# Experts of a two-layer block: x and y tiles for all pairs, six pairs of weight slots, down weights issued by ACT

## The chip, the cores and the metric

One core of a Trainium2 chip runs one program. The metric is device time in microseconds, the median of several runs. The change lies in the last of the program's stages.

## What is computed

The block is a convolutional attention layer, then a second attention layer with feed-forward, then a mixture of experts over 8 x 1024 tokens of 192 channels. Only the routed experts matter here: 32 experts, each taking up to 48 tokens (`CAPACITY`), with 464 inner channels.

```
xb = x[token_buf].reshape(E, CAP, H)              # gather: 48 tokens of each of 32 experts
gu = jnp.einsum('ech,ehf->ecf', xb, W_gate_up)    # 192 -> 2 x 464
g, u = jnp.split(gu, 2, axis=-1)
inter = jax.nn.silu(g) * u
yb = jnp.einsum('eci,eih->ech', inter, W_down)    # 464 -> 192
yb = yb * w_buf.reshape(E, CAP, 1)                # times the token's gate
routed = zeros.at[token_buf].add(yb)              # scatter-add
```

## The kernel before

`hybrid_block` calls the stages one after another; `experts_phase` is the last. A stage before it has written, in HBM, the normalised tokens with their gates (`z_gates`), the tokens chosen by each expert (`slots`), and all other terms of the output (`result`).

Two experts are a pair: their 48 rows lie at partitions 0 to 47 and 64 to 111 of an x tile, so that both go through TensorE side by side. Eight experts are a group; four pairs have their own x, y and weight slots (`PAIR_SLOTS`), and the 16 pairs go round these slots in four groups, the middle two in a hardware loop. The `Progress` objects count what each engine has finished.

- SP loads the slot numbers, the identity and then, expert by expert, the gate and up weights (`w_in`, L2197) and the down weights (`w_out`, L2200). From the second group on, it waits before the first until the input product that used the slot is done, before the second until the output product is.
- GpSimd clears the unused rows between the two experts (L2229), gathers the rows of x by an indirect DMA (L2215), eight experts at once at the start and the others two by two, each after y of the pair that had the x tile before. Scatters (L2224) add y to the output in HBM, one behind another: each waits for the last one to land, as two experts may hold the same token. On GpSimd's queue the two gathers of pair m+4 stand ahead of the two scatters of pair m.
- TensorE goes, for pair n: turn x of pair n+1 (L2256), input products of pair n (L2269), turn the inner values of pair n-1 (L2278), output products of pair n-2 (L2289).
- ACT copies the turned x (L2319), takes silu (L2324) and copies the turned inner values (L2330). VectorE makes the row numbers, multiplies silu with up (L2362) and multiplies the output with the gate (`weigh`, L2373), where it waits until the scatter that last read the y tile has landed.

In HBM a row of the gate and up weights is 928 numbers and a row of the down weights 192. Partition p of `w_in` takes channels p and 96 + p, which is two pieces of 3712 bytes, and partition p of `w_out` takes inner channels p, 116 + p, 232 + p and 348 + p, which is four pieces of 768 bytes.

Of the kernel before, what the change touches and what calls it, by code (L numbers as in the profile page):

```python
# [7 lines left out]
ALU = mybir.AluOpType  # L8
ACT = mybir.ActivationFunctionType
# [416 lines left out]
C = 192  # L426
# [1690 lines left out]
def experts_phase(nc, d, z_gates, slots, result):  # L2117

    SLOTS = 8
    PAIR_SLOTS = SLOTS // 2  # L2120
    GROUPS = EXPERTS // SLOTS
    SIDE_AT = P // 2
    BOTH = SIDE_AT + CAPACITY
    with ExitStack() as ctx:
# [8 lines left out]
        def per_pair(label, items=1):  # L2133
            return Progress(sem(label), [1] * (items * PAIR_SLOTS))

# [12 lines left out]
        y = [sb(f"y{n}", [BOTH, C]) for n in range(PAIR_SLOTS)]  # L2148
# [6 lines left out]
        x_cleared = sem("x_cleared")  # L2155
        w_loaded = [sem(f"w_loaded{n}") for n in range(SLOTS)]
        gathered = [sem(f"gathered{n}") for n in range(PAIR_SLOTS)]
        scattered = sem("scattered")
        pe_turn = sem("pe_turn")
        x_turned = per_pair("x_turned")  # L2160
        x_t_ready = per_pair("x_t_ready")
        in_made = per_pair("in_made")
        silu_ready = per_pair("silu_ready")
        inter_ready = per_pair("inter_ready")
        inter_turned = per_pair("inter_turned")
        inter_t_ready = per_pair("inter_t_ready")
        out_made = per_pair("out_made")
        y_ready = per_pair("y_ready", 2)

        def scattered_after(g, k):  # L2170

            return g * (16 * SLOTS) + 16 * (k + 1)
# [4 lines left out]
        def in_loop(engine, group):  # L2177

            group(0, True, False)
            with engine.Fori(1, GROUPS - 1) as g:  # L2180
                group(g, False, False)
            group(GROUPS - 1, False, True)

        with nc.Block() as block:
            @block.sync
            def _(sp):
                sp.dma_start(sums[:, :, :], slots.rearrange("k (c e) -> c k e", e=EXPERTS)).then_inc(sums_loaded, 16)
                sp.dma_start(ident[:, :], d["ident"]).then_inc(ident_loaded, 16)  # L2188

                def load_weights(g, k, first):  # L2190
                    expert = bass.ds(g * SLOTS + k, 1)
                    in_at = d["w_gate_up"][expert, :, :].rearrange("e (c p) f -> (e p) c f", p=CHUNK)
                    out_at = d["w_out"][expert, :, :].rearrange("e (k p) c -> (e p) k c", p=INNER_CHUNK)
                    if not first:

                        sp.wait_ge(in_made.sem, in_made.after(g, k // 2 - PAIR_SLOTS))
                    sp.dma_start(w_in[k][:, :, :], in_at).then_inc(w_loaded[k], 16)  # L2197
                    if not first:
                        sp.wait_ge(out_made.sem, out_made.after(g, k // 2 - PAIR_SLOTS))
                    sp.dma_start(w_out[k][:, :, :], out_at).then_inc(w_loaded[k], 16)  # L2200

                for k in range(SLOTS):
                    load_weights(0, k, True)
                with sp.Fori(1, GROUPS) as g:
                    for k in range(SLOTS):
                        load_weights(g, k, False)

            @block.gpsimd
            def _(pool):
                def gather(expert):  # L2210
                    n, at = expert // 2 % PAIR_SLOTS, rows_of(expert % 2)
# [3 lines left out]
                    nc.gpsimd.indirect_dma_start(out=x[n][at, :], out_offset=None, in_=z_gates.rearrange("b t c -> (b t) c"),  # L2215
                                                 in_offset=bass.IndirectOffsetOnAxis(ap=row_at[:, expert, 0:1], axis=0)).then_inc(gathered[n], 16)

                def scatter(expert):
                    n, at = expert // 2 % PAIR_SLOTS, rows_of(expert % 2)
                    pool.wait_ge(y_ready.sem, y_ready.after(0, expert))  # L2220

                    if expert:
                        pool.wait_ge(scattered, scattered_after(0, expert - 1))
                    nc.gpsimd.indirect_dma_start(out=result.rearrange("b t c -> (b t) c"), out_offset=bass.IndirectOffsetOnAxis(ap=row_at[:, expert, 1:2], axis=0),  # L2224
                                                 in_=y[n][at, :], in_offset=None, bounds_check=TOKENS - 1, oob_is_err=False,
                                                 compute_op=ALU.add).then_inc(scattered, 16)

                for n in range(PAIR_SLOTS):
                    nc.gpsimd.memset(x[n][STRIP:SIDE_AT, :], 0.0).then_inc(x_cleared, 1)  # L2229
                pool.wait_ge(x_cleared, PAIR_SLOTS)  # L2230
                pool.wait_ge(rows_made, 4)
                for expert in range(SLOTS):
                    gather(expert)
                for pair in range(EXPERTS // 2):
                    if pair < EXPERTS // 2 - PAIR_SLOTS:
                        for e in range(2):
                            gather(2 * pair + SLOTS + e)
                    for e in range(2):
                        scatter(2 * pair + e)
                pool.wait_ge(scattered, scattered_after(GROUPS - 1, SLOTS - 1))  # L2240

            @block.tensor
            def _(pe):
                for progress in (x_turned, in_made, inter_turned, out_made):
                    pe.sem_inc(progress.sem, progress.credit)
                pe.wait_ge(ident_loaded, 16)

                def turn(g, n):
                    slot = n % PAIR_SLOTS
                    pe.wait_ge(gathered[slot], (g + n // PAIR_SLOTS) * 32 + 32)  # L2250

                    pe.wait_ge(x_t_ready.sem, x_t_ready.after(g, n - 1))

                    pe.sem_inc(pe_turn, 1)
                    for c in range(CHUNKS):
                        tr = nc.tensor.transpose(ps_x[:, c * BOTH:(c + 1) * BOTH], x[slot][:, c * CHUNK:(c + 1) * CHUNK], ident[0:BOTH, 0:BOTH])  # L2256
                    tr.then_inc(x_turned.sem, 1)

                def go_in(g, n):
                    for e in range(2):  # L2260
                        pe.wait_ge(w_loaded[2 * n + e], g * 32 + 32)
                    pe.wait_ge(x_t_ready.sem, x_t_ready.after(g, n))

                    pe.wait_ge(inter_ready.sem, inter_ready.after(g, n - 2))
                    for part in range(2):
                        for c in range(CHUNKS):
                            for e in range(2):
                                at = rows_of(e, True)
                                mm = nc.tensor.matmul(ps_in[at, n % 2, part, 0:INNER], x_t[n % 2][:, c, at], w_in[2 * n + e][:, c, part * INNER:(part + 1) * INNER],  # L2269
                                                      start=(c == 0), stop=(c == CHUNKS - 1))  # L2270
                    mm.then_inc(in_made.sem, 1)

                def turn_inter(g, n):
                    pe.wait_ge(inter_ready.sem, inter_ready.after(g, n))

                    pe.wait_ge(inter_t_ready.sem, inter_t_ready.after(g, n - 1))
                    for k in range(INNER_CHUNKS):
                        tr = nc.tensor.transpose(ps_mid[:, k * BOTH:(k + 1) * BOTH], inter[:, n % 2, k * INNER_CHUNK:(k + 1) * INNER_CHUNK], ident[0:BOTH, 0:BOTH])  # L2278
                    tr.then_inc(inter_turned.sem, 1)

                def go_out(g, n):
                    slot = n % PAIR_SLOTS
                    pe.wait_ge(inter_t_ready.sem, inter_t_ready.after(g, n))

                    pe.wait_ge(y_ready.sem, y_ready.after(g, 2 * (n - 2) + 1))
                    for k in range(INNER_CHUNKS):
                        for e in range(2):
                            at = rows_of(e)
                            mm = nc.tensor.matmul(ps_y[at, n % 2, 0:C], inter_t[:, n % 2, k * BOTH + at.start:k * BOTH + at.stop], w_out[2 * slot + e][:, k, :],  # L2289
                                                  start=(k == 0), stop=(k == INNER_CHUNKS - 1))  # L2290
                    mm.then_inc(out_made.sem, 1)

                turn(0, 0)

                def group(g, first, last):
                    for n in range(PAIR_SLOTS):
# [191 lines left out]
```

## Time and profile before

| | us |
|---|---|
| median of 3 runs | 4838.69 (4829.95 to 4845.37) |
| the profiled execution | 4847.43 |
| its span, first to last instruction | 4845.9 |
| first load of the experts' stage | 4551.79 |
| last scatter issued | 4836.61 |

Times in the rows count from the start of the span of the profiled execution. A chain of waits is followed back from the last instruction: each step names what the next one waited for. A DMA step is the time from its issue to its landing. SPq is SP's queue; a row of it is the time that the issue of a DMA took, not the transfer.

### The profile page before, as it was taken

To read this page: it belongs to the slowest core of one execution; us is meant where nothing else is said; L and a number is where in the kernel's file an instruction comes from. 1 tells how busy PE (TensorE), PEld (TensorE's weight loads), DVE (VectorE), ACT (ScalarE), POOL (GpSimd) and SP (SyncE) were. 2 spreads that over 40 slices of the span, in tenths; PEclk is the share of its full clock that TensorE was granted. 3 is DMA by queue.
4 is the path that set the end of the run, shared out by engine and by line. 5 is a ranking of instruction groups with operands and counts; after the bars stand their busy time and mean duration, and the time that the engine had idled before them with its cause. 6 is when DMAs were issued, how large, how long until landed. Compare 5 with 4: busy or idle time off the path is not lost. (4 is left out here: it accounts for less than half of the span.)

```text
span 4845.9 us, 94133 instructions
## 1 busy us (share of the span) xinstructions
PE 4100.6 (85%) x27696; PEld 2614.8 (54%) x27696; DVE 3340.3 (69%) x6628; ACT 2755.2 (57%) x4213; POOL 2105.5 (43%) x1245
## 2 busy tenths in 40 slices
PE   7764999999999999848779899899987999999644
PEld 3322555555555555535534444444446888888421
DVE  8766999999999999936658888888873444344200
ACT  2222888888888888724457777777763333232100
POOL 6446999999999999944410000000001010000022
PEclk9876999999999999968889999999998999999876
DMA  4443222122222222138731111111114111110253
GB/s 139 159 155 105 69 76 62 51 81 69 76 72 73 72 77 68 35 81 247 229 111 47 43 43 43 44 43 43 43 37 103 41 34 37 34 47 15 81 142 90
DMA packets 436852, 377.44 MB, mean 78 GB/s; under 512 B 227731, under 2 KB 339117, under 8 KB 436778
## 3 DMA queue, kind: packets, MB, share of 16 engines
q1 hardware_dynamic: 430090, 360.14, 26.6%
q0 software_dynamic: 6688, 16.41, 1.3%
q8 instruction: 35, 0.57, 0.1%
q14 instruction: 39, 0.32, 0.0%
HBM read 234.56 MB, written 142.33 MB: 78 GB/s over the span
## 5 line engine op out<-in xcount | busy, mean ns | idle before, releaser
L335 DVE CUSTOM_DVE_ANT_0 first_negated<-first_ps_scores,first_masks 128x1024 f32<-128x1024 f32 x768 | 923.2, 1220 | 180.2 <-PE first_ps_scores L248 117.1
L387 ACT ACTIVATE first_probs<-first_negated,first_row_min 128x1024 f32<-128x1024 f32 x768 | 866.0, 1156 | 217.7 <-DVE first_row_min L335 202.3
L260 PE MATMUL first_ps_probs_t<-first_ident,first_probs 128*128 128x128 f32 x6144 | 836.5, 278 | 107.4 <-DVE first_probs_t L344 56.2
L260 PEld LDWEIGHTS first_ps_probs_t<-first_ident,first_probs 128*128 128x128 f32 x6144 | 713.3, 142 | 329.8 <-ACT first_probs L387 119.9
L898 POOL TENSOR_TENSOR lepe_total<-lepe_total,lepe_product 96x1024 f32<-96x1024 f32 x360 | 868.4, 2412 | 2.2
L888 POOL TENSOR_TENSOR lepe_product<-lepe_image,lepe_weights 96x1024 f32<-96x1024 f32 x360 | 698.6, 1942 | 25.9
L335 DVE CUSTOM_DVE_ANT_0 second_negated<-second_ps_scores,second_masks 128x128 f32<-128x128 f32 (+7 forms) x768 | 567.9, 753 | 192.6 <-PE second_ps_scores L248 169.2
L387 ACT ACTIVATE second_probs<-second_negated,second_row_min 128x128 f32<-128x128 f32 (+7 forms) x768 | 590.6, 779 | 120.6 <-DVE second_row_min L335 106.9
L260 PE MATMUL second_ps_probs_t<-second_ident,second_probs 128*128 128x128 f32 x3456 | 523.5, 279 | 63.2 <-ACT second_probs L387 62.8
L248 PE MATMUL first_ps_scores<-first_keys,first_queries 96*128 96x512 bf16 x1536 | 466.6, 385 | 73.1 <-DMA first_keys<-split_k 58.8
L396 ACT COPY first_probs_t<-first_ps_probs_t 128x512 f32<-128x512 f32 x768 | 414.2, 591 | 175.5 <-PE first_ps_probs_t L260 172.1
L1964 POOL MEMSET pe_eps<- 128x4 f32 x1 | 0.1, 102 | 1157.7 <-POOLq L47 1157.7
L344 DVE COPY first_probs_t<-first_ps_probs_t 128x512 f32<-128x512 f32 x768 | 492.6, 683 | 1.3 <-PE first_ps_probs_t L260 1.3
L260 PEld LDWEIGHTS second_ps_probs_t<-second_ident,second_probs 128*128 128x128 f32 x3456 | 384.2, 141 | 199.1 <-ACT second_probs L387 121.7
L278 PE MATMUL first_ps_out<-first_probs_t,first_values 128*32 128x512 f32 x3072 | 371.0, 601 | 8.3 <-DVE first_probs_t L344 0.9
L248 PE MATMUL second_ps_scores<-second_keys,second_queries 96*128 96x512 bf16 (+3 forms) x1152 | 316.0, 331 | 25.2 <-DMA second_keys<-split_k 18.7
L344 DVE COPY second_probs_t<-second_ps_probs_t 128x512 f32<-128x512 f32 (+1 forms) x576 | 327.2, 596 | 2.6 <-PE second_ps_probs_t L260 1.0
L278 PE MATMUL second_ps_out<-second_probs_t,second_values 128*32 128x512 f32 x2304 | 286.9, 600 | 48.6 <-DVE second_outs L353 24.8
L396 ACT COPY second_probs_t<-second_ps_probs_t 128x512 f32<-128x512 f32 (+1 forms) x576 | 234.5, 442 | 162.5 <-PE second_ps_probs_t L260 162.3
L248 PEld LDWEIGHTS first_ps_scores<-first_keys,first_queries 96*128 96x128 bf16 x1536 | 131.8, 99 | 262.7 <-issue 199.3
L2076 ACT ACTIVATE pe_silu<-pe_ps_big 116x512 f32<-116x512 f32 x128 | 76.7, 599 | 266.0 <-PE pe_ps_big L1682 265.9
L248 PEld LDWEIGHTS second_ps_scores<-second_keys,second_queries 96*128 96x128 bf16 x1152 | 97.4, 98 | 233.4 <-issue 119.6
(205 smaller groups left out, 5720.2 us busy)
## 6 DMA issues: line engine op xcount, KB each, us to landing
first_masks<-mask SPq DMA_DIRECT2D x96, 512.0 KB, 7.4
pf_w_in<-w_gate_up SPq DMA_DIRECT2D x32, 696.0 KB
split_k<-pa_parts SPq DMA_DIRECT2D x96, 192.0 KB
first_queries<-split_q SPq DMA_DIRECT2D x96, 192.0 KB, 2.6
first_keys<-split_k SPq DMA_DIRECT2D x96, 192.0 KB, 2.7
split_k<-pc_parts SPq DMA_DIRECT2D x96, 192.0 KB, 3.0
second_queries<-split_q SPq DMA_DIRECT2D x96, 192.0 KB
second_keys<-split_k SPq DMA_DIRECT2D x96, 192.0 KB
```

Of the source, the lines that this page charges most:

```text
L248: mm = nc.tensor.matmul(ps_scores[:, i % 2, at:to], queries[n][:, t * P:(t + 1) * P], keys[n][:, at:to], start=True, stop=True)
L260: tr = nc.tensor.transpose(ps_probs_t[:, h % RING, (b - first) * P:(b - first + 1) * P], probs[:, i % 2, b * P:(b + 1) * P], ident[:, :])
L278: mm = nc.tensor.matmul(ps_out[strip:strip + STRIP, :], values[n][:, b, :], probs_t[:, q % 2, b, :], start=(b < QUAD), stop=(b >= quad_blo ...
L335: nc.vector.tensor_tensor_reduce(negated[:, i % 2, 0:wide], ps_scores[:, i % 2, 0:wide], added, -1.0, 3.0e38, ALU.add, ALU.min, row_min[:, ...
L344: nc.vector.tensor_copy(probs_t[:, q % 2, half * QUAD:half * QUAD + some, t * P:(t + 1) * P], ps_probs_t[:, h % RING, 0:some * P].rearrang ...
L387: nc.scalar.activation(probs[:, i % 2, 0:wide], negated[:, i % 2, 0:wide], ACT.Exp, bias=row_min[:, i % items:i % items + 1], scale=-1.0). ...
L396: nc.scalar.copy(probs_t[:, q % 2, half * QUAD:half * QUAD + some, t * P:(t + 1) * P], ps_probs_t[:, h % RING, 0:some * P].rearrange("p (b ...
L888: nc.gpsimd.tensor_tensor(out, image[c][:, y:y + SIDE, x:x + SIDE], weights[:, c, k:k + 1].unsqueeze(2).to_broadcast([CHUNK, SIDE, SIDE]), ...
L898: nc.gpsimd.tensor_tensor(total[c][:, :, :], total[c][:, :, :], product[:, k % 2, :, :], ALU.add).then_inc(added.sem, 1)
L1964: nc.gpsimd.memset(fill, value).then_inc(fills_set, 1)
L2076: nc.scalar.activation(silu[:, k % 2, :], ps_big[0:SHARED_CHUNK, 0, :], ACT.Silu).then_inc(silu_ready.sem, 1)
```

## The change

All 16 pairs get their own part of one x tile and one y tile. Gathers of the first eight pairs are issued at once and those of pair m+8 ahead of the scatters of pair m; they wait for no y. The multiplication by the gate waits for no scatter. GpSimd clears the rows between the experts for four pairs, VectorE for the other twelve, and the gathers from pair 4 on wait for that. Weights have slots for six pairs (`HELD`) instead of four. SP issues the gate and up weights, ACT the down weights: twelve DMAs ahead of its first copy, later two after `copy_inter` of each pair, behind a wait for the output product that used the slot. The channels are dealt so that every partition takes one piece: partition p of `w_in` has channels 2p and 2p+1 (7424 bytes), partition p of `w_out` inner channels 4p to 4p+3 (3072 bytes). The transposes pick every second and every fourth column to match. The hardware loop is written out, and semaphores count from zero. The order of the steps on TensorE, and the chain of the scatters, are as before.

```diff
-    SLOTS = 8
-    PAIR_SLOTS = SLOTS // 2
-    GROUPS = EXPERTS // SLOTS
+    PAIRS = EXPERTS // 2
+    HELD = 6
+    EARLY = 4
...
-        w_in = [sb(f"w_in{n}", [CHUNK, CHUNKS, 2 * INNER]) for n in range(SLOTS)]
-        w_out = [sb(f"w_out{n}", [INNER_CHUNK, INNER_CHUNKS, C]) for n in range(SLOTS)]
-        x = [sb(f"x{n}", [BOTH, C + EXPERTS]) for n in range(PAIR_SLOTS)]
+        w_in = [sb(f"w_in{n}", [CHUNK, CHUNKS, 2 * INNER]) for n in range(2 * HELD)]
+        w_out = [sb(f"w_out{n}", [INNER_CHUNK, INNER_CHUNKS, C]) for n in range(2 * HELD)]
+        x = sb("x", [BOTH, PAIRS, C + EXPERTS])
...
-        y = [sb(f"y{n}", [BOTH, C]) for n in range(PAIR_SLOTS)]
+        y = sb("y", [BOTH, PAIRS, C])
...
+        def load_in(engine, m):
+            if m >= HELD:
+                engine.wait_ge(in_made, m - HELD + 1)
+            for e in range(2):
+                engine.dma_start(w_in[2 * (m % HELD) + e][:, :, :],
+                                 d["w_gate_up"][2 * m + e].rearrange("(p c) f -> p c f", c=CHUNKS)).then_inc(w_in_loaded[m % HELD], 16)
+
+        def load_out(engine, m):
+            if m >= HELD:
+                engine.wait_ge(out_made, m - HELD + 1)
+            for e in range(2):
+                engine.dma_start(w_out[2 * (m % HELD) + e][:, :, :],
+                                 d["w_out"][2 * m + e].rearrange("(p k) c -> p k c", k=INNER_CHUNKS)).then_inc(w_out_loaded[m % HELD], 16)
...
-                for k in range(SLOTS):
-                    load_weights(0, k, True)
-                with sp.Fori(1, GROUPS) as g:
-                    for k in range(SLOTS):
-                        load_weights(g, k, False)
+                for m in range(PAIRS):
+                    load_in(sp, m)
...
-                    if expert >= SLOTS:
-
-                        pool.wait_ge(y_ready.sem, y_ready.after(0, expert - SLOTS))
...
+                nc.gpsimd.memset(x[STRIP:SIDE_AT, 0:EARLY, :], 0.0).then_inc(x_cleared, 1)
+                pool.wait_ge(x_cleared, 1)
                 pool.wait_ge(rows_made, 4)
+                for m in range(EARLY):
+                    gather(m)
+                pool.wait_ge(rest_cleared, 1)
+                for m in range(EARLY, 2 * EARLY):
+                    gather(m)
+                for m in range(PAIRS):
+                    if m < PAIRS - 2 * EARLY:
+                        gather(m + 2 * EARLY)
+                    scatter(m)
...
+                        tr = nc.tensor.transpose(ps_x[:, c * BOTH:(c + 1) * BOTH], x[:, m, c:C:CHUNKS], ident[0:BOTH, 0:BOTH])
...
+                        tr = nc.tensor.transpose(ps_mid[:, k * BOTH:(k + 1) * BOTH], inter[:, m % 2, k:INNER:INNER_CHUNKS], ident[0:BOTH, 0:BOTH])
...
+                for m in range(HELD):
+                    load_out(act, m)
+                copy_x(0)
+                for m in range(PAIRS):
+                    if m + 1 < PAIRS:
+                        copy_x(m + 1)
+                    take_silu(m)
+                    if m > 0:
+                        copy_inter(m - 1)
+                    if m > 1 and m - 2 + HELD < PAIRS:
+                        load_out(act, m - 2 + HELD)
+                copy_inter(PAIRS - 1)
...
+                nc.vector.memset(x[STRIP:SIDE_AT, EARLY:PAIRS, :], 0.0).then_inc(rest_cleared, 1)
...
-                        if not first:
-                            dve.wait_ge(scattered, scattered_after(g, 2 * n + e - (SLOTS if n >= 0 else PAIR_SLOTS)))
```

## Rows read from the trace of the kernel before

**Rows 1.** The page: its first line, and the last chain's shares by line.

```profile
span 4845.9 us, 94133 instructions
...
DMA pf_x<-z_gates,pf_row_at 1%; PE pf_ps_in L2269 1%; DMA out<-pf_y,pf_row_at 1%; SPq L2197 0%; PE pf_ps_y L2289 0%; DMA pf_w_out<-w_out 0%; PE pf_ps_x L2256 0%; PE pf_ps_mid L2278 0%; DVE pf_y L2373 0%; POOL pf_x L2215 0%; SPq L2200 0%; POOL out L2224 0%; POOLq L2224 0%; DVEq L2373 0%; SPq L2188 0%
```

**Rows 2.** Chain of waits, one turn of the experts: start, duration, what.

```profile
4691.18 0.42 DVE pf_y L2373
...
4693.08 7.42 DMA pf_x<-z_gates,pf_row_at
...
4700.73 0.58 PE pf_ps_x L2256 x2
4701.31 5.22 PE pf_ps_in L2269 x15
4706.53 0.53 PE pf_ps_mid L2278 x4
4707.05 1.46 PE pf_ps_y L2289 x16
...
4708.77 0.42 DVE pf_y L2373
```

**Rows 3.** Timeline of GpSimd, scatters: start, duration, idle before and its releaser.

```profile
4608.98 1.46 POOL L2224 DMA_INDIRECT out<-pf_y,pf_row_at  x1 [0.30 <-issue]
...
4642.56 1.42 POOL L2224 DMA_INDIRECT out<-pf_y,pf_row_at  x1 [0.30 <-issue]
4650.08 1.37 POOL L2224 DMA_INDIRECT out<-pf_y,pf_row_at  x1 [6.09 <-DMA out<-pf_y,pf_row_at]
...
4811.65 1.34 POOL L2224 DMA_INDIRECT out<-pf_y,pf_row_at  x1 [6.03 <-DVE pf_y L2373]
...
4836.61 1.34 POOL L2224 DMA_INDIRECT out<-pf_y,pf_row_at  x1 [2.26 <-DMA out<-pf_y,pf_row_at]
```

**Rows 4.** Timeline of SP's queue, first weight loads: start, time of the issue.

```profile
4552.64 0.42 SPq L2197 DMA_DIRECT2D pf_w_in<-w_gate_up  x1
4553.10 0.36 SPq L2200 DMA_DIRECT2D pf_w_out<-w_out  x1
4553.50 3.69 SPq L2197 DMA_DIRECT2D pf_w_in<-w_gate_up  x1
...
4557.87 7.45 SPq L2197 DMA_DIRECT2D pf_w_in<-w_gate_up  x1
```

**Rows 5.** DMA issues of the experts' stage by line: count, size of one.

```profile
pf_w_in<-w_gate_up SPq DMA_DIRECT2D x32, 696.0 KB
pf_w_out<-w_out SPq DMA_DIRECT2D x32, 348.0 KB
```

**Rows 6.** DMA activity, 4592.5 to 4599.5 us, 40 slices: busy tenths, GB/s.

```profile
DMA  2222297585999999999956534322232222222223
GB/s 86 108 91 83 92 245 156 156 219 181 321 330 320 307 312 298 244 222 265 239 133 151 142 83 108 100 99 91 94 128 102 106 85 106 106 115 78 86 87 113
```

**Rows 7.** DMA activity, 3650 to 3675 us, and one of its issues.

```profile
DMA  9969899999999999999832224895488989999999
...
pe_w_down<-w_down SPq DMA_DIRECT2D x1, 696.0 KB
```

**Rows 8.** Timeline of all engines, first pairs: start, duration, engine, line.

```profile
4564.86 0.34 ACT L2319 COPY pf_x_t<-pf_ps_x 96x224 f32<-96x224 f32 x1 [31.46 <-PE pf_ps_x L2256]
...
4571.90 5.09 PE L2269 MATMUL pf_ps_in<-pf_w_in,pf_x_t 96*64 96x464 f32 x16 [5.74 <-issue]
...
4585.43 5.15 PE L2269 MATMUL pf_ps_in<-pf_w_in,pf_x_t 96*64 96x464 f32 x16 [8.11 <-issue]
...
4598.48 5.46 PE L2269 MATMUL pf_ps_in<-pf_w_in,pf_x_t 96*64 96x464 f32 x16 [7.17 <-issue]
```

**Rows 9.** DMA activity, 567 to 585 us, the first attention's mask loads.

```profile
DMA  0199879999798979999999999999999520000091
GB/s 0 16 124 225 200 282 391 410 391 346 291 346 346 355 246 401 391 410 419 382 410 419 437 419 428 419 419 419 346 232 200 128 82 14 0 0 0 8 123 15
```

More of the change, by code:

```diff
@@ L2218, in scatter @@
[L2218 to L2226, printed above, removed]
@@ L2240, in _, with gather, scatter @@
-                pool.wait_ge(scattered, scattered_after(GROUPS - 1, SLOTS - 1))
+                def gather(m):
+                    for e in range(2):
+                        nc.gpsimd.indirect_dma_start(out=x[rows_of(e), m, :], out_offset=None, in_=z_gates.rearrange("b t c -> (b t) c"),
+                                                     in_offset=bass.IndirectOffsetOnAxis(ap=row_at[:, 2 * m + e, 0:1], axis=0)).then_inc(gathered[m], 16)
+                def scatter(m):
+                    for e in range(2):
+                        expert = 2 * m + e
+                        pool.wait_ge(y_ready, expert + 1)
+                        if expert:
+                            pool.wait_ge(scattered, 16 * expert)
+                        nc.gpsimd.indirect_dma_start(out=result.rearrange("b t c -> (b t) c"), out_offset=bass.IndirectOffsetOnAxis(ap=row_at[:, expert, 1:2], axis=0),
+                                                     in_=y[rows_of(e), m, :], in_offset=None, bounds_check=TOKENS - 1, oob_is_err=False,
+                                                     compute_op=ALU.add).then_inc(scattered, 16)
@@ L2242, in _ @@
+                pool.wait_ge(scattered, 16 * EXPERTS)
             @block.tensor
             def _(pe):
-                for progress in (x_turned, in_made, inter_turned, out_made):
-                    pe.sem_inc(progress.sem, progress.credit)
                 pe.wait_ge(ident_loaded, 16)
[L2248 to L2254, printed above, removed]
-                    for c in range(CHUNKS):
-                        tr = nc.tensor.transpose(ps_x[:, c * BOTH:(c + 1) * BOTH], x[slot][:, c * CHUNK:(c + 1) * CHUNK], ident[0:BOTH, 0:BOTH])
-                    tr.then_inc(x_turned.sem, 1)
@@ L2259, in go_in, with turn @@
[L2259 to L2264, printed above, removed]
+                def turn(m):
+                    pe.wait_ge(gathered[m], 32)
+                    if m > 0:
+                        pe.wait_ge(x_t_ready, m)
+                    for c in range(CHUNKS):
+                        tr = nc.tensor.transpose(ps_x[:, c * BOTH:(c + 1) * BOTH], x[:, m, c:C:CHUNKS], ident[0:BOTH, 0:BOTH])
+                    tr.then_inc(x_turned, 1)
@@ L2293, in _ @@
-                turn(0, 0)
-                def group(g, first, last):
-                    for n in range(PAIR_SLOTS):
-                        if not (last and n == PAIR_SLOTS - 1):
-                            turn(g, n + 1)
-                        go_in(g, n)
-                        if not (first and n < 1):
-                            turn_inter(g, n - 1)
-                        if not (first and n < 2):
-                            go_out(g, n - 2)
-                in_loop(pe, group)
@@ L2310, in _ @@
+                turn_inter(PAIRS - 1)
+                go_out(PAIRS - 2)
+                go_out(PAIRS - 1)
             @block.scalar
             def _(act):
[L2312 to L2319 removed]
@@ L2332, in _, with copy_x @@
-                copy_x(0, 0)
-                def group(g, first, last):
-                    for n in range(PAIR_SLOTS):
-                        if not (last and n == PAIR_SLOTS - 1):
-                            copy_x(g, n + 1)
-                        take_silu(g, n)
-                        if not (first and n < 1):
-                            copy_inter(g, n - 1)
-                in_loop(act, group)
-                copy_inter(GROUPS - 1, PAIR_SLOTS - 1)
+                def copy_x(m):
+                    act.wait_ge(x_turned, m + 1)
+                    if m > 1:
+                        act.wait_ge(in_made, m - 1)
+                    nc.scalar.copy(x_t[m % 2][:, :, :].rearrange("p c s -> p (c s)"), ps_x[:, 0:CHUNKS * BOTH]).then_inc(x_t_ready, 1)
@@ L2371, in weigh @@
-                        if not first:
-                            dve.wait_ge(scattered, scattered_after(g, 2 * n + e - (SLOTS if n >= 0 else PAIR_SLOTS)))
-                        nc.vector.tensor_scalar(y[slot][at, :], ps_y[at, n % 2, 0:C], x[slot][at, bass.ds(expert + C, 1)], None, ALU.mult).then_inc(y_ready.sem, 1)
-                def group(g, first, last):
-                    for n in range(PAIR_SLOTS):
-                        multiply(g, n)
-                        if not (first and n < 2):
-                            weigh(g, n - 2, first)
@@ L2386, in hybrid_block @@
+                weigh(PAIRS - 1)
 def hybrid_block(nc, d, result):
```

151 lines of the change are left out of this document (62 added, 89 removed).

## The prediction, made before the changed kernel ran

> **What bounds the kernel now.** The change touches only the last stage, so I first read where that stage lies: the span is 4845.9 us [rows 1], the chain of waits enters the experts with their first loads at about 4552 us and ends with a scatter issued at 4836.61 us [rows 3], 9.3 us before the end of the span. The stage is thus some 285 us, 6% of the kernel. All before it is identical text, and I give it no change.
>
> Second, the chain of waits inside the stage [rows 2]. One turn goes from one multiplication of y (4691.18) to that of the next pair (4708.77): 17.6 us. In it the gather takes 7.42 us from issue to landing, TensorE 0.58 + 5.22 + 0.53 + 1.46 = 7.8 us, the rest is the multiplication and issue time. The loop closes because there are only four x tiles: gather of pair m+4 waits for y of pair m, the turn of x for the gather, y for the turn. There are twelve such turns, one for each pair from 4 to 15; this is one of the longer ones.
>
> Third, GpSimd's timeline [rows 3], because scatters are chained one behind another (each waits for the one ahead to land, and for nothing else in the tail). From issue to issue a scatter takes 4642.56 to 4650.08 = 7.5 us while weights are moving; after the last weights, eight of them from 4811.65 to 4836.61 take 24.96 / 7 = 3.57 us each. This is hidden today, since two loaded scatters (15 us) fit under a turn of 17.6 us.
>
> Fourth, the DMAs. An expert is 696 KB of gate and up weights and 348 KB of down weights [rows 5]. A fine slice of the transfer activity [rows 6] shows two levels: nine tenths of the 16 engines at some 300 GB/s for about 2.6 us, then two tenths at about 100 GB/s for about 4 us. The first is the gate and up load with its 96 partitions, the second the down load with its 116 partitions, which evidently runs on about four engines. Another load with 116 partitions and other pieces, the shared down weights, also leaves a stretch at two tenths [rows 7], so I take it that the partitions decide and not the pieces.
>
> **The change, part by part.** *Gathers.* With x and y for all 16 pairs, the gather no longer waits for y, and the multiplication no longer for a scatter. Eight pairs are gathered at once, the others ahead of the scatters. This removes the loop above: the 7.42 us gather leaves the path. What is late next is the slower of three chains.
>
> *TensorE.* Its work per pair is 7.8 us by the row, about 8.1 with the waits between. 16 pairs are 130 us. The transposes now read every second or fourth element; no row has that. Their weight loads cannot be much under today's, and if they doubled (some 0.9 us per pair) the pair would be 9 us. I take 8.1: it lies under the weights either way.
>
> *Weights.* On the four busy engines an expert costs 696/16 + 348/4 = 130.5 KB, a pair 261 KB, 267 thousand bytes. At the start, with the loads back to back, the first three pairs begin their input products at 4571.90, 4585.43 and 4598.48 [rows 8], so a pair took 13.3 us, 20 GB/s per engine. Twelve engines idle for the 4 us of each down load, because SP cannot get the next one out: its issue of a gate and up load blocks 3.7 to 7.5 us [rows 4]. With two queues the down loads of ACT fill the four engines while SP's go to all 16. The mask loads, pieces of 4096 bytes on all engines, reach 419 GB/s, 26.2 per engine [rows 9]. At that rate a pair takes 267 / 26.2 = 10.2 us. Bounds are therefore 10.2 and 13.3 us (today's with gathers in between); I take 11.0, near the lower end because 768-byte pieces become 3072 and 3712 become 7424. From 4553.5 us, 16 x 11.0 = 176, so weights end at **4730 us** (4717 to 4766). Six pairs held instead of four keep both queues supplied: 16 x 8.1 of TensorE from about 4590 is 4720, so slots come free in time.
>
> *ACT's issues.* Twelve down loads stand ahead of the first copy of x on ACT's queue, and behind it wait the turn of pair 1 and the first matmuls. An unblocked issue is about 0.4 us, so 12 cost 5 us and nothing is lost (first copy now at 4564.86 [rows 8]). If ACT is let go only when nearly all 12 have drained, that is 6 x 11 less two loads, about 4612 us. SP's queue blocks with two to three loads outstanding today; down loads now have a quarter of the pieces. I take 4590. Three input products, two turns and one output product later, 3 x 5.3 + 4.5 = 20 us, the first scatter goes out at **4610 us** (4588 to 4632; today 4608.98 [rows 3]). Later, each pair's two issues stand ahead of the next copy of x, but TensorE already has the x of one pair ahead, so some 6 us of blocking are covered; if ACT is paced by the queue, a turn is one pair of down loads plus 1.5 us, still within the weights' pace.
>
> *Scatters.* They become the path: 32 in a chain. Under load 7.5 us today. Nothing shows them beside two hardware queues with pieces four and two times as long. Below: the tail's 3.57. Above: today's surplus over the tail is 3.9 us; if a scatter now waits twice, each time behind one load of each queue (87 KB and 43.5 KB at 26.2 GB/s, 3.4 and 1.7 us), it takes 3.6 + 10.2 = 13.8 us. I take **9 us**, nearer to today's row, as the bytes ahead are the same. The gathers issued ahead of a scatter lie under the flight of the scatter before.
>
> *Small things.* The clearing moves partly to VectorE (12 pairs; the loop's registers and the Progress credits go away): under the first load. More semaphores to clear at the end: zero to 1 us; I take zero.
>
> *Sum.* While weights run, (4730 - 4610) / 9 = 13.3 scatters; 18.7 remain at 3.57 = 66.7 us. Span: 4730 + 66.7 - 3.6 (the last counts only its issue) + 9.3 = **4802 us**, against 4845.9: -44 us. The profiled execution took 4847.43 us, 8.7 above the median of 4838.69, so I take the difference from the median: 4838.7 - 44 = **4795 us**. Part of what the shorter turns bring is given back, since the scatters that today hide inside the turns pile up behind the weights.
>
> **Rule against row, first.** The activity rows show four engines busy throughout and twelve with gaps. The Trainium skill, "DMA: Bandwidth & Descriptors", section "Issuing engines are not separate DMA queues", says that DMAs of all issuing engines run on the same 16 engines, and that issuing from several saves only sequencer time. By that the second queue moves no more, as the row of the four engines bears out, and the sum would come out as the third rival's.
>
> **Rule against row, second.** The loaded scatter's surplus is 3.9 us, far above what its few rows need. The same page, "Queues, rings and completion order", says that an engine takes turns between queues by packets of up to 64 descriptors. By that rule, an estimate, today's down load of 116 pieces per engine would make packets of at most 64 x 768 bytes, 1.9 us at the masks' rate, two of which are the row's surplus; 29 pieces of 3072 bytes would be one packet of 3.4 us, and the sum would come out as the second rival's.
>
> **The rivals.** *One, scatters are light (4745 us, chance 0.09).* If pieces interleave finely, a scatter takes 4 us, keeps up with the pairs, and the kernel ends one pair after the weights: 4730 + 8 + 2 x 3.6 + 5.7, about 4751, -95. Against it: 7.5 us today.
>
> *Two, scatters starve (4812 us, chance 0.2).* At 13.8 us each, 120/13.8 = 8.7 are done under load, 23.3 x 3.57 = 83 remain, the span is 4819, -27, 4812 on the median; with none at all done under load, 4730 + 32 x 3.57 + 5.7 = 4850, no change. For it: two queues and longer pieces ahead of every row.
>
> *Three, the weights come no faster (4817 us, chance 0.12).* The four engines stay at 13.3 us per pair, weights end at 4766, (4766 - 4610)/9 = 17.3 scatters are done, 14.7 x 3.57 = 52.5 remain: 4824, -22. For it: they are busy all the time at the start today. Against: the masks' 26.2 GB/s.
>
> *Four, slower (4868 us, chance 0.04).* Both at once: weights until 4766 and a loaded scatter so late that few pass. Each scatter left for the tail costs 3.57; 4766 + 5.7 + 3.57 x (32 - n) passes today's 4846 by 0.3% from n under 7, a loaded scatter of over 22 us, three times today's; with n = 3 the span is 4875, +29, 4868 on the median.
>
> *Five, the down loads spread over all engines (4760 us, chance 0.05),* one piece per partition being laid out otherwise. A pair of weights then takes 2088 KB at 419 GB/s, 5.1 us, and TensorE's 8.1 sets the pace from about 4570: 4700, 4590 for the first scatter, 110/7.5 = 14.7 done, 17.3 x 3.57 = 62 remain: 4767, -79. Against it: both loads with 116 partitions show two tenths [rows 6, 7].
>
> **How the numbers follow.** The forecast itself has 0.5. 0.3% of the time is 14.5 us, about what a measurement of this kernel tells from no change: under 4824 is faster, over 4853 slower. Low end: weights at 10.2 (4717), first scatter at 4590, 7.5 us each: 16.9 under load, 15.1 x 3.57 = 54, span 4777, 4769 on the median's scale; five more for rivals one and five. High end: rival two with a pair of weights at 12.3 us (weights until 4750, 10.1 done, 21.9 x 3.57 = 78, span 4834), 4827, taken as 4828. That leaves out rivals one, five and four and the worst of two, some 0.2. Faster 0.87, same 0.09, slower 0.04.
>
> **What would show it.** Right: no wait of a gather on y; TensorE waiting for weights, not for x; a second hardware queue with the down loads; the last weights near 4730; 12 to 15 scatters by then; the chain's last part a run of scatters at 3.6 us. The first copy of x at 4565, 4590 or 4612 tells of ACT's queue. Wrong if loaded scatters are under 5 or over 14 us, if a pair of weights still takes 13 us, or if TensorE stands still for ACT in every pair.

## The result, and the profile after

The changed kernel takes 4818.89 us (median of 20 runs; the kernel before 4836.64 in the same count): ratio 0.9962, interval 0.9953 to 0.9971, 18 us faster. The forecast was a gain of 44 us. The time lies in the stated range, but the gain is less than half of what was forecast.

In the profiled execution the stage runs from its first load at 4549.91 to the last scatter's issue at 4816.95, 267.0 us; before it was 284.8 [rows 3]. The difference, 17.8 us, is all of the gain. The stage begins between 4528 and 4552 us in the profiles of this document, through the stages ahead of it. So where kernels are compared, times count from the stage's own first load; the lines shown keep the times of the profile.

The chain that ended last, on the page: shares of the span by engine and by line.

```profile
DMA 3%; ACTq 1%; issue 1%; PE 0%; POOLq 0%; POOL 0%; DVE 0%; ACT 0%
DMA out<-pf_y,pf_row_at 3%; ACTq L2177 1%; PE pf_ps_in L2243 0%; PE pf_ps_y L2265 0%; POOL out L2202 0%; PE pf_ps_x L2230 0%; PE pf_ps_mid L2253 0%; POOLq L2202 0%; POOLq L2201 0%; DVE pf_y L2341 0%; ACT pf_x_t L2289 0%
```

The gather is gone from the chain of [rows 1, 2]. In its place stand the scatters and ACT's queue. The same chain in time: start, duration, what.

```profile
4552.81 31.67 ACTq L2177
...
4584.51 13.44 ACTq L2177
...
4613.29 3.67 ACTq L2177
...
4617.01 0.35 ACT pf_x_t L2289
...
4618.09 6.38 PE pf_ps_in L2243 x15
...
4638.01 0.43 DVE pf_y L2341
...
4638.86 9.76 DMA out<-pf_y,pf_row_at
```

Five down loads are taken at once, the sixth blocks ACT for 31.67 us, and the first copy of x runs at 4617.01, 67 us into the stage; before it was 13 us into the stage, at 4564.86 [rows 8]. Who waited for whom in the stage (total, times, longest) says the same:

```profile
ACT pf_x_t L2289 <- issue: 174.2, 9, 85.5
POOL out L2202 <- DMA out<-pf_y,pf_row_at: 118.8, 31, 9.5
...
PE pf_ps_x L2230 <- ACT pf_x_t L2289: 89.5, 5, 50.5
POOL out L2202 <- DVE pf_y L2341: 62.0, 1, 62.0
...
PE pf_ps_x L2230 <- DMA pf_x<-z_gates,pf_row_at: 21.9, 1, 21.9
```

No gather waits for y any more. TensorE waits for ACT's copy, and ACT for its own issues (the longest of these waits, 85.5 us, begins 18 us ahead of the stage). Only the first scatter waits for y; each of the other 31 waits for the scatter ahead of it to land. GpSimd's timeline, four scatters (compare [rows 3]):

```profile
4638.86 1.46 POOL L2202 DMA_INDIRECT out<-pf_y,pf_row_at  x1 [62.00 <-DVE pf_y L2341]
...
4682.46 1.37 POOL L2202 DMA_INDIRECT out<-pf_y,pf_row_at  x1 [5.75 <-DMA out<-pf_y,pf_row_at]
...
4763.40 1.33 POOL L2202 DMA_INDIRECT out<-pf_y,pf_row_at  x1 [3.13 <-DMA out<-pf_y,pf_row_at]
...
4816.95 1.33 POOL L2202 DMA_INDIRECT out<-pf_y,pf_row_at  x1 [2.34 <-DMA out<-pf_y,pf_row_at]
```

The first is issued at 4638.86, 16 pass until the weights' last bytes at about 4761 (8.0 us from issue to issue on average), and the last 16 take 3.57 us each. So the stage ends as forecast, by weights' end plus the scatters that are left; both the end of the weights and the first scatter came late.

DMA activity of the changed kernel from 4565 to 4585 us (queue: packets, MB, share of 16 engines; q1 is SP's, q10 ACT's, q0 GpSimd's).

```profile
DMA  9979999999999999998899998989899998999999
...
q1 hardware_dynamic: 656, 4.17, 81.3%
q0 software_dynamic: 486, 0.64, 14.5%
q10 hardware_dynamic: 119, 0.35, 7.2%
```

The same from 4600 to 4617 us:

```profile
DMA  2222222222222222222222222222222222222222
...
q10 hardware_dynamic: 529, 1.56, 23.4%
q1 hardware_dynamic: 26, 0.16, 2.2%
```

In the first, SP's gate and up loads fill all 16 engines, at 258 GB/s with all that runs, and ACT's queue gets 0.35 MB in 20 us. In the second, it has its engines, about four by the activity, nearly to itself: 1.56 MB in 17 us, 92 GB/s.

### The profile page after: what moved, and what is told of

Its sections match the earlier page's. It is cut to its first block and busy times, and to the rows that moved or that the text cites. A ratio compares the mean times of both kernels' runs of the same rounds, so it can differ in the third digit from the quotient of the medians.

```text
span 4826.3 us, 93900 instructions
## 1 busy us (share of the span) xinstructions
PE 4081.8 (85%) x27696; PEld 2613.9 (54%) x27696; DVE 3345.5 (69%) x6629; ACT 2752.8 (57%) x4213; POOL 2102.3 (44%) x1242
```

## The experiments

Two terms of the sum came late, so there are two theories. **F**: the four engines that carry the down loads are the bound of the weights, whichever queue feeds them; ACT's queue only delays the first scatter. **Q**: ACT, stuck in its issues, holds TensorE, TensorE the slots, and so the weights. The results in one table. Ratios are to the kernel before, run beside; stage times are from one profiled execution each, the weights' end read from the transfer activity to about 2 us. Where the ratios of two kernels overlap, a difference of a few us between their stages rests on one profile of each.

| kernel | ratio (95%) | first scatter | weights end | last scatter |
|---|---|---|---|---|
| before | 1 | 57 | 256 | 284.8 |
| changed | 0.9962 (0.9953 to 0.9971) | 89 | 211 | 267.0 |
| sp_issues | 0.9923 (0.9905 to 0.9941) | 49 | 212 | 246.2 |
| act_late | 0.9932 (0.9920 to 0.9945) | 69 | 210 | 254.4 |
| held4 | 0.9946 (0.9930 to 0.9961) | 65 | 212 | 256.8 |
| old_pieces | 0.9973 (0.9959 to 0.9987) | 94 | 224 | 272.5 |
| sp_old4 | 0.9940 (0.9927 to 0.9954) | 48 | 226 | 250.1 |
| split_act | 0.9878 (0.9858 to 0.9899) | 43 | 154 | 229.3 |
| split_sp | 0.9873 (0.9851 to 0.9895) | 38 | 160 | 230.0 |
| split_sp3 | 0.9862 (0.9845 to 0.9878) | 39 | 170 | 225.2 |
| split_old | 0.9869 (0.9851 to 0.9886) | 40 | 164 | 230.2 |
| split_fine | 0.9912 (0.9897 to 0.9926) | 42 | 168 | 236.3 |
| before_split | 1.0051 (1.0036 to 1.0067) | 43 | 262 | 298.0 |
| full_rows | 0.9846 (0.9817 to 0.9875) | 31 | 136 | 207.4 |

**Down loads issued by SP (sp_issues).**

```diff
                 for m in range(PAIRS):
                     load_in(sp, m)
+                    load_out(sp, m)
...
-                for m in range(HELD):
-                    load_out(act, m)
                 copy_x(0)
...
-                    if m > 1 and m - 2 + HELD < PAIRS:
-                        load_out(act, m - 2 + HELD)
```

> As the changed kernel, but SP issues the down weights too, right behind the gate and up weights of the same pair; nothing stands ahead of ACT's copies. Times count from the stage's first load; in the changed kernel the first scatter goes out at 89 us, the last weights land at 207, the last scatter goes out at 267. Theory F (four DMA engines carry the down loads and are the bound; ACT's queue only delays the first scatter): weights still end at 200 to 210, first scatter at 50 to 55, so some 19 scatters under load instead of 15, last scatter near 251, about 16 us faster than the changed kernel. Theory Q (ACT, stuck in its issues, holds TensorE and with it the weight slots): weights end near 180, last scatter near 237, about 30 us faster. If two queues were worth something by themselves, weights end later than 215.

First and last scatter, in GpSimd's timeline (the stage begins at 4533.73):

```profile
4582.44 1.46 POOL L2203 DMA_INDIRECT out<-pf_y,pf_row_at  x1 [24.43 <-DVE pf_y L2338]
...
4779.89 1.33 POOL L2203 DMA_INDIRECT out<-pf_y,pf_row_at  x1 [2.35 <-DMA out<-pf_y,pf_row_at]
```

Weights end at 212 us, as in the changed kernel (211; the expectation still had 207), though ACT is free; only the first scatter is 40 us earlier, and six more scatters pass under load. That is F, 5 us better than it expected, and against Q. Issuing by ACT costs this kernel 21 us of its stage.

**The same load on all engines (split_act, split_sp).** In split_act ACT stays the issuer, in split_sp it is SP; the counts that TensorE waits for follow.

```diff
             for e in range(2):
-                engine.dma_start(w_out[...][:, :, :], from_hbm).then_inc(w_out_loaded[m % HELD], 16)
+                for at in (slice(0, 112), slice(112, INNER_CHUNK)):
+                    engine.dma_start(w_out[...][at, :, :], from_hbm[at]).then_inc(w_out_loaded[m % HELD], 16)
```

> As the changed kernel, but each down load is two DMAs, partitions 0 to 111 and 112 to 115, still issued by ACT. Theory F: the 112 partitions go over all 16 engines, a pair of weights takes about 8 us, weights end near 140 us into the stage, first scatter near 70, last scatter near 222, about 45 us faster than the changed kernel. Theory Q: twice as many issues stand on ACT, TensorE is held as before, weights end at 190 or later, at most 10 us faster.

> Both: down loads in 112 and 4 partitions, all issued by SP. Theory F: weights end near 140 us into the stage, first scatter at 45 to 50, last scatter near 212, about 55 us faster than the changed kernel. Theory Q: as with SP's issues alone, weights near 180, about 30 us faster than the changed kernel.

Activity of split_sp over 240 us from the stage's first load:

```profile
DMA  7999999999999999999999999830100001010010
GB/s 191 257 236 262 240 244 243 253 247 262 241 251 248 231 219 215 215 213 223 220 197 213 196 203 204 178 84 10 24 9 6 6 0 12 6 9 6 0 12 0
```

No stretch at two tenths is left, and weights end at 160 and 154 us instead of 211. The four engines were the bound. F was 14 to 20 us too early with the weights, since 16 engines here move 200 to 260 GB/s. A loaded scatter now takes 9 to 13 us from issue to issue, 11.7 in the mean of split_act and 10.9 of split_sp, and still the stage is 37 us shorter than in the changed kernel. With the engines evenly loaded, it no longer matters to the end of the stage whether ACT issues (229.3 and 230.0 us; split_act has its first copy of x at 25 us).

**Pieces, slots and the tiles alone (old_pieces, held4, sp_old4, act_late).** old_pieces takes the four expressions of before:

```diff
-rearrange("(p c) f -> p c f", c=CHUNKS)    x[:, m, c:C:CHUNKS]
+rearrange("(c p) f -> p c f", c=CHUNKS)    x[:, m, c * CHUNK:(c + 1) * CHUNK]
-rearrange("(p k) c -> p k c", k=INNER_CHUNKS)    inter[:, m % 2, k:INNER:INNER_CHUNKS]
+rearrange("(k p) c -> p k c", k=INNER_CHUNKS)    inter[:, m % 2, k * INNER_CHUNK:(k + 1) * INNER_CHUNK]
```

> As the changed kernel, but the weights in the pieces of before: two of 3712 bytes and four of 768 bytes per partition, and the transposes read adjacent columns. Theory F: an engine moves bytes at the same rate either way, weights end at 200 to 215 us, within 8 us of the changed kernel; a loaded scatter stays near 8 us. Theory Q: 116 pieces per engine fill ACT's queue sooner, the first copy of x comes later than 67 us, at least 10 us slower than the changed kernel. If the longer pieces are what makes a loaded scatter long, it falls to 7 us.

Weights end at 224 us, past F's 200 to 215: an engine does not move both pieces at the same rate (the down loads alone, near the end, run at 89 GB/s here and 99 in the changed kernel). So the longer pieces bring the weights' end forward by 13 us, and the stage's end by 5.5; the ratios of the two kernels overlap. The first copy of x comes 9 us later than in the changed kernel, as Q said, but the stage is not the 10 us longer that Q asked for. Activity from 4552 to 4572 us, all 16 engines busy:

```profile
q1 hardware_dynamic: 1268, 4.37, 86.1%
q0 software_dynamic: 478, 0.64, 13.3%
q10 hardware_dynamic: 261, 0.20, 4.7%
```

Against the changed kernel's stretch above, this shows how an engine shares itself out. q1 has 16 engines, q10 four. By its bytes q1 moved 4.37 MB / 3712 = 1177 pieces, 74 per engine, against 261/4 = 65 of q10; in the changed kernel, 4.17 MB / 7424 = 562, it is 35 against 29. (The other packets of q1 are of a few bytes.) In number of pieces the queues come out nearly even, though one load has 12 pieces on an engine from SP and 116 from ACT here, 6 and 29 there: turns of whole loads would favour ACT. So each queue gets bytes in proportion to its piece: 273 KB against 50 KB here, 261 against 88 there. ACT's smaller pieces lose to SP's larger ones until SP has none left.

held4 has `HELD = 4` in place of 6.

> The changed kernel with weight slots for four pairs instead of six; nothing else. Theory F (four DMA engines carry the down loads and set the weights' end; ACT's queue only delays the first scatter): eight instead of twelve issues stand ahead of ACT's first copy, so the first scatter comes near 70 us into the stage instead of 89, weights still end at 205 to 215, last scatter near 259 instead of 267. Rival: six slots are needed to keep the queues supplied; then weights end later than 220 us and the kernel is no faster than the changed one.

ACT's queue and first copy (the stage begins at 4545.94):

```profile
4545.94 42.78 ACTq L2177 DMA_DIRECT2D pf_w_out<-w_out  x8
4588.77 0.34 ACT L2289 COPY pf_x_t<-pf_ps_x 96x224 f32<-96x224 f32 x1 [61.23 <-issue]
```

Eight issues block for 42.78 us, twelve for 67.06. With ACT as issuer, two more pairs of slots cost 10 us of the stage; the weights' end doesn't move. That is F.

sp_old4 joins the edits of sp_issues, old_pieces and held4: what is left of the change are the x and y tiles, and the loop written out.

> The x and y tiles for all pairs alone: four pairs of weight slots, all weights issued by SP pair by pair, the old pieces and transposes. Theory F: the four engines need 13.3 us per pair, weights end at 213 to 222 us into the stage, first scatter near 57, some 21 scatters under load, last scatter near 254: 30 us faster than the kernel before and 13 faster than the changed one, which would mean that the other three parts together lose. Rival: with four slots the loads wait for slots, weights end later than 230 us, last scatter after 267.

The tiles alone take the stage from 284.8 to 250.1 us, 17 us under the full change; in the medians it is some 11 us, and the two intervals just touch. The weights' end, 226, lies 4 us past F's range and under the rival's 230. Weights end 14 us later than in sp_issues, which has longer pieces and six slots, yet the last scatter only 4: each scatter that a later end lets pass is one fewer in the tail.

act_late keeps ACT and moves its issues:

```diff
-                for m in range(HELD):
+                for m in range(2):
                     load_out(act, m)
...
-                    if m > 1 and m - 2 + HELD < PAIRS:
-                        load_out(act, m - 2 + HELD)
+                    if m + 2 < PAIRS:
+                        load_out(act, m + 2)
```

> The changed kernel with ACT's down loads put elsewhere on its queue: those of pairs 0 and 1 ahead of the first copy of x, those of pair m+2 behind the copies of pair m. Six slots, same queues, same pieces. Theory F (ACT's queue only delays the first scatter, the four engines set the weights' end): first copy of x by 25 us into the stage instead of 67, weights still end at 205 to 215, first scatter near 60, last near 255, 12 us faster than the changed kernel. Rival: an issue inside the loop blocks as long as the ones ahead did, as SP's twelve gate and up loads are served first; then the first scatter stays at 80 us or later and the kernel is no faster than the changed one.

ACT's queue (the stage begins at 4535.16):

```profile
4535.16 2.18 ACTq L2177 DMA_DIRECT2D pf_w_out<-w_out  x4
...
4570.00 18.47 ACTq L2177 DMA_DIRECT2D pf_w_out<-w_out  x1
...
4588.49 12.71 ACTq L2177 DMA_DIRECT2D pf_w_out<-w_out  x1
```

Both in part: four issues pass in 2 us and the first copy runs at 17 us, but the third pair's issues block for 31 us, so the first scatter comes at 69, between F's 60 and the rival's 80. The end is F's, 254.4.

**What makes a loaded scatter long (split_fine, split_sp3, split_old).** All start from split_sp. split_fine cuts each load by partitions (32 + 32 + 32 and 48 + 48 + 16 + 4), split_sp3 has `HELD = 3`, split_old the old pieces.

> As down loads in 112 and 4 partitions with all issues by SP, but each weight load is cut by partitions into smaller DMAs: gate and up 32 + 32 + 32, down 48 + 48 + 16 + 4. Theory D (a loaded scatter waits behind whole DMAs of its engines, some three of them): loaded scatters fall from 11.5 to 6 or 7 us, last scatter at 205 to 210 us into the stage instead of 230. Theory S (the wait is the fill of the engines, whatever the cut): loaded scatters stay at 11 to 12 us, last scatter at 225 to 235.

> Down loads in 112 and 4 partitions, all issued by SP, with three pairs of weight slots instead of six. If a loaded scatter waits for the backlog queued on its engines, half the backlog brings it from 11 us to 8 or less, and the last scatter comes near 215 us into the stage. If the wait is that of a busy engine whatever lies queued behind, it stays at 10 to 12 us while loads run; weights end at 160 to 175, last scatter at 230 to 240.

> Down loads in 112 and 4 partitions, all issued by SP, six slots, with the pieces of before (3712 and 768 bytes). If the wait of a loaded scatter is a number of pieces, it falls from 11 us to 7 or less, and the last scatter comes near 205 us into the stage; if it is a number of bytes, it stays at 10 to 12 us, and the last scatter comes at 228 to 240.

From issue to issue a scatter takes 10.4 us with smaller DMAs and 10.0 with smaller pieces, against 10.9: neither the DMAs, for which theory D had 6 or 7, nor the number of pieces make the wait. With half the slots the mean falls to 8.6, but not as expected. GpSimd's timeline of split_sp3:

```profile
4645.74 1.40 POOL L2204 DMA_INDIRECT out<-pf_y,pf_row_at  x1 [6.85 <-DMA out<-pf_y,pf_row_at]
4654.64 1.37 POOL L2204 DMA_INDIRECT out<-pf_y,pf_row_at  x1 [7.51 <-DVE pf_y L2339]
...
4664.63 1.39 POOL L2204 DMA_INDIRECT out<-pf_y,pf_row_at  x1 [6.17 <-DMA out<-pf_y,pf_row_at]
4667.99 1.35 POOL L2204 DMA_INDIRECT out<-pf_y,pf_row_at  x1 [1.97 <-DMA out<-pf_y,pf_row_at]
```

Its DMA activity from 4640 to 4690 us, in 40 slices of 1.25 us:

```profile
DMA  9999999994059999995000012114999999999999
```

Around 4664 us the engines stand idle for want of slots, and there a scatter takes 3.4 us; where they run, 8.5 to 11. A gate and up load lands 10 us after its issue here and 27 us in split_sp, so the backlog is well under half; yet beside busy engines a scatter still takes 9.9 us in the mean. So the wait is that of busy engines far more than of a queued backlog. What in a busy engine makes it is not settled. split_sp3 has the lowest ratio of the kernels that keep the whole computation, 0.9862, but its interval overlaps with those of split_sp and split_old.

**The kernel before with split loads (before_split).** The diff is that of split_act, in `load_weights`.

> The kernel before with each down load in two DMAs, partitions 0 to 111 and 112 to 115; nothing else. Its turn is set by the gather, not by the weights, so faster weights can only shorten the gather's landing (7.4 us in the row, 5.3 at the least): a turn of 15 to 17.5 us instead of 17, last scatter at 262 to 285 us into the stage instead of 285. If weights were what bounds the kernel before, the turn falls below 12 us and the last scatter comes before 230.

This missed: the stage grows by 13 us. GpSimd's timeline shows one turn:

```profile
4650.73 1.40 POOL L2225 DMA_INDIRECT out<-pf_y,pf_row_at  x1 [0.32 <-issue]
4659.80 1.37 POOL L2225 DMA_INDIRECT out<-pf_y,pf_row_at  x1 [7.66 <-DMA out<-pf_y,pf_row_at]
...
4671.68 1.39 POOL L2225 DMA_INDIRECT out<-pf_y,pf_row_at  x1 [0.30 <-issue]
```

From scatter to scatter it takes 9.1 and 11.9 us, 21 in all. The gather on the chain of waits in this turn:

```profile
4670.46 9.96 DMA pf_x<-z_gates,pf_row_at
```

All 16 engines are now busy while a load runs. Both gathers and scatters land later (the gathers on the chain take 8.0 to 10.0 us here, 7.42 in [rows 2]), and the loop through them still sets the turn; the weights' end, 262 us, follows it. Weights were not the bound before; spreading the down loads helps only after the tiles have broken the loop.

**The rate of the gate and up loads (full_rows).** split_sp with the same bytes on 128 partitions. The weights land in other places, so this kernel's products are other numbers; it serves only to time the loads. The load's edit:

```diff
-w_in[...][:, :, :], d["w_gate_up"][2 * m + e].rearrange("(p c) f -> p c f", c=CHUNKS)
+w_in[...][:, :, :].rearrange("p c f -> p (c f)")[:, 0:FILL], d["w_gate_up"][2 * m + e].rearrange("r f -> (r f)").rearrange("(p j) -> p j", p=P)
```

> Measures one disputed cost: with down loads in 112 and 4 partitions and all issued by SP (six slots), each gate and up load puts its bytes on 128 partitions of 5568 bytes instead of 96 of 7424; the same bytes in the same order from HBM, but they land in other places of the slot, and the rest of each slot is set to a constant once, so the experts' products are other numbers. If the 96 partitions are what holds all 16 engines at 250 GB/s, where mask loads on 128 reach 400, the loads now run at 330 GB/s or more and weights end before 130 us into the stage instead of 157. If the rate is set elsewhere (HBM, the gathers and scatters beside), weights end at 145 or later and the rate stays at 220 to 260 GB/s. The last scatter moves little either way, to 215 to 235, since fewer scatters pass under a shorter load.

DMA activity over the 40 us from 5 us into the stage, split_sp and then full_rows:

```profile
DMA packets 2643, 9.85 MB, mean 246 GB/s; under 512 B 584, under 2 KB 590, under 8 KB 2642
DMA packets 3610, 12.17 MB, mean 304 GB/s; under 512 B 680, under 2 KB 728, under 8 KB 3608
```

Both in part: it moves 304 GB/s where split_sp moves 246, and weights end at 136 us, between the two expectations; the last scatter, at 207 us, comes earlier than either had it. The pieces are also shorter, 5568 bytes for 7424, but shorter pieces alone end the weights no earlier (split_old 164, split_sp 160). So the 96 partitions hold part of the rate, but not all: the masks' 419 GB/s [rows 9] is not reached, and what holds the rest stays open.

## Why the prediction was wrong in size

**Gathers, tail and the form of the sum: right.** The loop is broken, scatters are the path, their tail takes 3.57 us each. With the measured terms the sum gives (4761 - 4638.9) / 8.0 = 15.3 scatters under load, 16.7 x 3.57 = 60, 4761 + 60 + 5.7 = 4827, against a span of 4826.3.

**Weights: mis-sized, 13.1 us per pair instead of 11.0.** This was one of the prediction's own signs of being wrong. Weights end 211 us into the stage; counted from 1.7 us into it, as the prediction did, that is (211 - 1.7) / 16. The step took the masks' 26.2 GB/s per engine for all loads. While the gate and up loads ran, 16 engines moved about 250 GB/s, some 16 per engine, and the down loads ran at 23 to 25 on each of four. On each of those four a pair's gate and up loads are 89 thousand bytes and its down loads 178 thousand; at 16 and 24 GB/s that is 5.6 + 7.4 = 13.0 us, an estimate from these rates. Longer pieces brought the weights' end forward by 13 us (old_pieces), not by the 37 that lie between 13.3 and 11.0 over 16 pairs. The second queue gave nothing: sp_issues has the same end. That was the third rival, with 13.3 us and 4817 us; it got 0.12, since I weighed the masks' row above the rows of the very loads in question. That its time came within 2 us is in part luck, as it had the first scatter 31 us too early and the loaded scatter 1 us too long. The Trainium skill, "DMA: Bandwidth & Descriptors", "Issuing engines are not separate DMA queues", says that a second issuer saves only time on the sequencer; the trace agrees on the bandwidth (212 us against 211), while on ACT's sequencer it cost time, 67 us of issues.

**ACT's issues: mis-sized, and beyond the range.** The first copy came 67 us into the stage; taken were 38, with 60 at the most (4590 and 4612). The first scatter came at 89 instead of 58. The upper bound let both queues drain side by side and stop two loads early. The changed kernel's DMA activity from the stage's first load to 4617 us:

```profile
q1 hardware_dynamic: 1648, 8.64, 49.2%
q10 hardware_dynamic: 968, 2.88, 13.2%
```

SP's twelve loads, their pieces being the larger, got most of the bytes and were through at 52 us, when fewer than four of ACT's twelve had moved. ACT was let go at 67 us, with 2.88 MB or eight loads moved and four still outstanding. Some 31 us late are 3.8 scatters, 14 us. The two misses, with 8.0 us in place of 9 for a loaded scatter, make the 26 us between a last scatter at 241 us and one at 267; the spans, 4802 and 4826, differ by 24, as the stage began 2 us earlier. That the time still lies in the range is in part luck: the upper end was made of scatters of 13.8 us and weights until 4750, and neither came.

**Blocking inside the loop: wrong.** I let TensorE cover 6 us of it. It was up to 19 us, and after the first copy TensorE stood still for ACT four more times, 39 us in all. The granted clock shows it: 0.52, the lower of its two levels, in the stretch after the first stop, then 1.00, and 0.53 after another.

```profile
4617.00:4632.00 15.00, 14.51 (x42) 4.78 (x42) 0.64 (x1) 2.11 (x5) 0.00 (x0) 0.52 0.58 158
4632.00:4648.00 16.00, 16.00 (x107) 7.65 (x107) 3.58 (x7) 3.29 (x7) 1.46 (x1) 1.00 1.01 250
4654.00:4666.00 12.00, 10.64 (x38) 4.20 (x38) 1.38 (x3) 1.22 (x3) 1.40 (x1) 0.53 0.61 177
```

(Stretch, length, busy us of PE, PEld, DVE, ACT and POOL with counts, granted clock, DMA share, GB/s.) It cost nothing at the end: after the first scatter none waited for y, and the weights ended when they do in sp_issues, where ACT issues nothing.

**Scatters: taken well, for a reason that does not hold.** 8.0 us against 9. The number is a mean of two levels that the prediction did not have: 6.4 to 6.9 us where only the down loads run, on four engines, and mostly 7 to 11 where all 16 are at work. Taken was 9 because the bytes ahead of a scatter stay the same, but split_sp3 has far fewer bytes ahead and nearly the same scatter. The second rival's 13.8 us did not come: longer pieces change a loaded scatter by under 1 us (split_old against split_sp, 10.0 and 10.9). The Trainium skill, "DMA: Bandwidth & Descriptors", "Queues, rings and completion order", lets an engine take a packet of up to 64 descriptors before it turns to the next queue. I had made of it turns as long as a whole load's pieces on an engine; the counts of 35 to 29 and 74 to 65 pieces exclude such turns, and how many pieces do make one they don't tell.

## What to carry over

Before a load is moved to a second queue, ask how many engines it runs on: here the load on four engines stayed the bound from either queue, and splitting 116 partitions into 112 and 4 did what six slots, longer pieces and a second queue together did not. An engine that issues more DMAs ahead of its own work than its queue takes stands still until the queue moves: here four or five loads passed at once, and twelve held ACT for 67 us. Two queues on one engine were served about piece for piece, so the one with the smaller pieces got the fewer bytes. Where a chain of small DMAs runs beside a bulk load, cost the chain in both states and count how many links are left when the load ends.

## What the runs showed that I had not expected

Spreading the down loads over all engines made the kernel before slower by 0.5%. Two queues on one engine got nearly equal numbers of pieces, not of bytes (35 against 29, 74 against 65 per engine). The same bytes on 128 partitions instead of 96 raised the rate of all loads from 246 to 304 GB/s over the first 40 us. A scatter of 48 rows takes 3.2 to 4.1 us from issue to issue beside idle engines, about 6.5 beside four busy ones and mostly 9 to 12 beside sixteen; the pieces, the cut of the DMAs and the backlog changed that by 1 us at most.
